# Another order of VectorE's small operations in the edge stage, and the packed row scaled by GpSimd

### What is the reference?

```python
h = (x @ W.T).reshape(n, H, D)                       # H = 8, D = 32
s_src = jnp.einsum('nhd,hd->nh', h, a_src)
s_dst = jnp.einsum('nhd,hd->nh', h, a_dst)
attn = s_src[:, None, :] + s_dst[None, :, :]
attn = attn + adj_matrix[:, :, None] * We[:, 0] + be
mask = (adj_matrix > 0)[:, :, None]
attn = jnp.where(mask, attn, -jnp.inf)
attn = jax.nn.leaky_relu(attn, ALPHA)
attn = jax.nn.softmax(attn, axis=1)
h_out = jnp.einsum('ijh,jhd->ihd', attn, h).reshape(n, H * D)
return h_out + x @ Wr.T + br
```

### What does the change do?

The scaling of the packed row (`scale` with its third group) moves from VectorE to GpSimd, ahead of the eighth gather of the tile two further on. TensorE waits for it with a semaphore of its own. The order of `pack` and `soften` steps on VectorE is another.

```diff
--- before.py
+++ after.py
@@ -41,6 +41,7 @@
 PRE = 3
 SOFT = 11
 SUM_AT = 5120
+SCALE_AT = 8
 EXC = 2
 PER_P = 8
 X_FIRST = 6
@@ -576,7 +577,7 @@
                 taken, spare_col_done, gone_back, given = sem("taken"), sem("spare_col_done"), sem("gone_back"), sem("given")
                 folded, counted, compared = sem("folded"), sem("counted"), sem("compared")
                 self_in = [sem(f"self_in{n}") for n in range(NEARS)]
-                negated, merged_raw = sem("negated"), sem("merged_raw")
+                negated, merged_raw, packed_scaled = sem("negated"), sem("merged_raw"), sem("packed_scaled")
                 scanned, decoded, columns_done, scored = sem("scanned"), sem("decoded"), sem("columns_done"), sem("scored")
                 resid_in = [sem(f"resid_in{r}") for r in range(RESIDS)]
                 x_stored = [sem(f"x_stored{r}") for r in range(RESIDS)]
@@ -655,7 +656,10 @@
                             u, n = tile % 2, tile % NEARS * SLOTS
                             wait(pe, added, tile - 1)
                             for g, (k0, k1) in enumerate(GROUPS):
-                                pe.wait_ge(near_scaled, tile * NG + g + 1)
+                                if k0 < DENSE:
+                                    pe.wait_ge(near_scaled, tile * (NG - 1) + g + 1)
+                                else:
+                                    pe.wait_ge(packed_scaled, tile + 1)
                                 for k in range(k0, k1):
                                     by = ident[:] if k < DENSE else owner[:, tile % 4, :]
                                     mm = pe.matmul(p_o[u][:], by, near[:, n + k, 0:C], start=k == 0, stop=k == SLOTS - 1)
@@ -721,7 +725,7 @@
 
                         def exponentials(tile):
                             act.wait_ge(soft, tile * SOFT + 6)
-                            wait(act, near_scaled, (tile - 1) * NG)
+                            wait(act, near_scaled, (tile - 1) * (NG - 1))
                             nc.scalar.activation(w[:, tile % 2, :, :], z[:], ACT.Exp).then_inc(exped, 1)
                         count_edges(0)
                         sum_edges(0, 0)
@@ -739,19 +743,31 @@
                     def _(pool):
                         nc.gpsimd.memset(near[:], 0.0).then_inc(cleared, 1)
                         pool.wait_ge(cleared, 1)
-                        for tile in range(NT):
-                            n = tile % NEARS
-                            pool.wait_ge(columns_done, tile + 1)
-                            for g, (k0, k1) in enumerate(GROUPS):
-                                wait(pool, summed, (tile - NEARS) * NG + g + 1)
-                                for k in range(max(k0, 1), k1):
-                                    if k == DENSE:
-                                        pool.wait_ge(spare_col_done, tile + 1)
-                                    by = column[:, tile % 3, k:k + 1] if k < DENSE else spare_col[:, tile % 2:tile % 2 + 1]
-                                    pool.indirect_dma_start(
-                                        out=near[:, n * SLOTS + k, :], out_offset=None, in_=node_table,
-                                        in_offset=bass.IndirectOffsetOnAxis(ap=by, axis=0),
-                                        bounds_check=N - 1, oob_is_err=False).then_inc(near_in[n], 16)
+                        def scale_packed(tile):
+                            at = tile % NEARS * SLOTS + DENSE
+                            pool.wait_ge(soft, (tile + 1) * SOFT)
+                            scale_rows(nc.gpsimd, near[:, at:at + 1, 0:C], spare_w[:].unsqueeze(1), 1).then_inc(packed_scaled, 1)
+
+                        def gather(tile, k, by, signal):
+                            pool.indirect_dma_start(
+                                out=near[:, tile % NEARS * SLOTS + k, :], out_offset=None, in_=node_table,
+                                in_offset=bass.IndirectOffsetOnAxis(ap=by, axis=0),
+                                bounds_check=N - 1, oob_is_err=False).then_inc(signal, 16)
+                        for tile in range(NT + 2):
+                            if tile < NT:
+                                signal = near_in[tile % NEARS]
+                                pool.wait_ge(columns_done, tile + 1)
+                                for g, (k0, k1) in enumerate(GROUPS[:-1]):
+                                    wait(pool, summed, (tile - NEARS) * NG + g + 1)
+                                    for k in range(max(k0, 1), k1):
+                                        if k == SCALE_AT and tile >= 2:
+                                            scale_packed(tile - 2)
+                                        gather(tile, k, column[:, tile % 3, k:k + 1], signal)
+                                wait(pool, summed, (tile - NEARS + 1) * NG)
+                                pool.wait_ge(spare_col_done, tile + 1)
+                                gather(tile, DENSE, spare_col[:, tile % 2:tile % 2 + 1], signal)
+                            else:
+                                scale_packed(tile - 2)
 
                     @block.vector
                     def _(dve):
@@ -918,13 +934,13 @@
                                 v.tensor_tensor(spare_w8[:], chosen8, p_give[u].rearrange("p (k h) -> p k h", h=H), ALU.mult).then_inc(soft, 1)
                             elif n == 10:
                                 dve.wait_ge(soft, at + 10)
+                                wait(dve, packed_scaled, tile)
                                 v.tensor_reduce(spare_w[:], spare_w8[:].rearrange("p k h -> p h k"), AX.X, ALU.add).then_inc(soft, 1)
 
                         def scale(tile, g):
                             u, b, (k0, k1) = tile % 2, tile % NEARS * SLOTS, GROUPS[g]
-                            dve.wait_ge(soft, tile * SOFT + (9 if k0 < DENSE else 11))
-                            weight = w[:, u, k0:k1, :] if k0 < DENSE else spare_w[:].unsqueeze(1)
-                            scale_rows(v, near[:, b + k0:b + k1, 0:C], weight, k1 - k0).then_inc(near_scaled, 1)
+                            dve.wait_ge(soft, tile * SOFT + 9)
+                            scale_rows(v, near[:, b + k0:b + k1, 0:C], w[:, u, k0:k1, :], k1 - k0).then_inc(near_scaled, 1)
 
                         def add(tile):
                             dve.wait_ge(summed, (tile + 1) * NG)
@@ -945,11 +961,25 @@
                                 prefold(i + 1)
                             if i + 2 < NT:
                                 negate_self(i + 2)
-                            for n in range(6):
-                                if scans:
-                                    pack(i, n)
-                                if softens:
-                                    soften(i - 2, n)
+                            if softens:
+                                soften(i - 2, 0)
+                            if scans:
+                                pack(i, 0)
+                                pack(i, 1)
+                                pack(i, 2)
+                            if softens:
+                                soften(i - 2, 1)
+                                soften(i - 2, 2)
+                                soften(i - 2, 3)
+                            if scans:
+                                pack(i, 3)
+                                pack(i, 4)
+                            if softens:
+                                soften(i - 2, 4)
+                            if scans:
+                                pack(i, 5)
+                            if softens:
+                                soften(i - 2, 5)
                             if scans:
                                 pack(i, 6)
                                 score_edges(i)
@@ -964,7 +994,6 @@
                                 scale(i - 2, 1)
                                 soften(i - 2, 9)
                                 soften(i - 2, 10)
-                                scale(i - 2, 2)
                             if i == NT:
                                 compare()
```

### What does the profiler show before the change?

The page is one execution under the profiler, slowest core; times in us unless marked ns, Lnnn a source line. Parts: engine busy times, 40 slices in busy tenths (PEclk is TensorE's granted clock), DMA queues, the critical chain, the costliest instruction groups (busy, mean ns, idle before and its releaser), DMA issues. The chain is left out here.

```text
span 1913.4 us, 24257 instructions
## 1 busy us (share of the span) xinstructions
PE 1642.5 (86%) x5844; PEld 1000.9 (52%) x5844; DVE 1528.3 (80%) x4417; ACT 1268.4 (66%) x1824; POOL 1073.6 (56%) x916
## 2 busy tenths in 40 slices
PE   7997788988999999999988989965878798953898
PEld 6883455555555555555555555552333354532777
DVE  5664899999999999999999999977899989616122
ACT  2336988888898888888888888803767668621000
POOL 2333777777777777777777777735235384300620
PEclk9998999999999999999999999977999999976899
DMA  7676898888898889989898888725243131130476
GB/s 198 192 265 242 334 348 339 330 325 336 342 338 326 334 337 348 343 319 342 326 349 335 333 326 335 261 55 174 75 161 99 67 97 53 53 136 1 132 205 184
DMA packets 150089, 463.78 MB, mean 242 GB/s; under 512 B 33530, under 2 KB 103439, under 8 KB 141526
## 3 DMA queue, kind: packets, MB, share of 16 engines
q1 hardware_dynamic: 105730, 369.34, 51.2%
q0 software_dynamic: 33792, 83.86, 14.4%
q10 hardware_dynamic: 10448, 9.26, 1.4%
HBM read 428.84 MB, written 51.65 MB: 251 GB/s over the span
## 5 line engine op out<-in xcount | busy, mean ns | idle before, releaser
L751 POOL DMA_INDIRECT near<-node_table,column x576 | 725.8, 1260 | 289.5 <-issue 151.5
L719 ACT ACTIVATE seen<-adj 128x5120 bf16<-128x5120 f32 (+1 forms) x128 | 462.0, 3609 | 2.0
L714 ACT ACTIVATE seen<-adj 128x8192 bf16<-128x8192 f32 x64 | 450.0, 7031 | 15.5 <-PEq L332 9.4
L644 PE MATMUL p_f<-adj,fold_diag 128*128 128x512 f32 x768 | 393.3, 621 | 11.8 <-PEq L332 9.2
L644 PE MATMUL p_f<-half,fold_diag 128*128 128x512 f32 x640 | 302.0, 603 | 0.0
L661 PE MATMUL p_o<-near,ident 128*128 128x256 f32 x1280 | 294.2, 386 | 3.1 <-DVE near L566 3.1
L661 PEld LDWEIGHTS p_o<-near,ident 128*128 128x128 f32 x1280 | 248.2, 194 | 65.0 <-issue 32.4
L1301 ACT ACTIVATE ex<-logit,top 128x64 f32<-128x64 f32 x528 | 176.0, 337 | 46.1 <-DVE top L1228 46.0
L1467 POOL TENSOR_TENSOR slice_sum<-slice_sum,sw 128x512 f32<-128x512 f32 x65 | 84.2, 1295 | 191.1 <-DVE sw L1238 179.8
L566 DVE TENSOR_TENSOR near<-near,w 128x1280 f32<-128x1280 f32 x128 | 185.2, 1488 | 2.2
L644 PEld LDWEIGHTS p_f<-half,fold_diag 128*128 128x128 f32 x640 | 118.5, 193 | 126.9 <-issue 126.9
(11 more groups left out here) (316 smaller groups left out, 2615.8 us busy)
## 6 DMA issues: line engine op xcount, KB each, us to landing
adj<-in_adj SPq DMA_DIRECT2D x64, 4096.0 KB
slice_weights_t<-sw_t SPq DMA_DIRECT2D x66, 256.0 KB, 2.0
big<-slice_weights_t SPq DMA_DIRECT2D x66, 256.0 KB, 3.0
near<-node_table,column POOLq DMA_INDIRECT x576
node_table<-row_out SPq DMA_DIRECT2D x64, 132.0 KB, 3.5
resid<-residual_rows SPq DMA_DIRECT2D x64, 132.0 KB, 3.2
near<-node_table SPq DMA_DIRECT2D x64, 132.0 KB
x_rows<-resid SPq DMA_DIRECT2D x64, 128.0 KB, 2.2
```

Of the source, the lines that this page charges most:

```text
L644: mm = pe.matmul(p_f[u][:, side * SPAN:(side + 1) * SPAN], fold_diag[:, g * P:(g + 1) * P], src[:, block * SPAN:(block + 1) * SPAN], start ...
L714: nc.scalar.activation(seen[:], adj[:, u, :], ACT.Sign, accum_out=count[:, tile:tile + 1]).then_inc(counted, 1)
L719: nc.scalar.activation(seen[:, at], adj[:, tile % 2, at], ACT.Abs, accum_out=totals[:, part, tile:tile + 1]).then_inc(counted, 1)
L751: pool.indirect_dma_start(out=near[:, n * SLOTS + k, :], out_offset=None, in_=node_table, in_offset=bass.IndirectOffsetOnAxis(ap=by, axis= ...
```

### How long did it take before?

| what | us |
|---|---|
| time, median of 3 runs (lowest to highest) | 1917.5 (1911.75 to 1920.4) |
| the profiled execution's own time | 1915.15 |
| its span in the profile | 1913.4 |
| TensorE matmul, busy | 1642.5 (86%) |
| VectorE, busy | 1528.3 (80%) |
| ScalarE, busy | 1268.4 (66%) |
| GpSimd, busy | 1073.6 (56%) |

### What happened to the run time?

Change in run time: -1.4%.

| what | before | after |
|---|---|---|
| time, median (lowest to highest), us | 1916.08 (1911.75 to 1920.4, 4 runs) | 1888.99 (1881.48 to 1893.97, 4 runs) |
| ratio after to before, 95% interval | | 0.9855 (0.9815 to 0.9896) |
| the profiled execution's own time and its span, us | 1915.15 and 1913.4 | 1888.13 and 1886.3 |
| VectorE busy, us | 1528.3 (80%) | 1530.3 (81%) |
| TensorE matmul busy, us | 1642.5 (86%) | 1637.3 (87%) |

The kernel is 1.4% faster, 27 us. All of it lies in the edge stage: from the first prefold (`half<-adj` on VectorE) to the last one 1075.2 us passed before and 1048.3 us after. The mean spacing of two prefolds between 300 and 1100 us fell from 17.09 to 16.63 us a tile, 0.46 us.

What follows compares the result with a forecast made beforehand. VectorE was taken to set the edge stage's pace, gaining about 0.85 us a tile, with TensorE close behind; 0.82 us a tile was counted over 63 tiles, 52 us, giving 1866 us, 1850 to 1894 in 8 of 10 cases.

Steps and rivals of the forecast that it cites:

- VectorE is the bound, and its one regular wait would go: Edge stage: VectorE, 95% busy, sets the pace; its only regular wait, 0.61 us a tile before `take`, gets filled.
- Filling the wait gains 0.61 us, and the dependences that lie bare in the new order cost 0.1: VectorE's packing: softmax operations fill the 0.61 us wait; first three packing steps, now consecutive, cost an estimated 0.1 us.
- the three steps counted for it: Three softmax operations of 0.33, 0.20 and 0.29 us, placed between the payload and the copy `take` to fill its wait.
- The product's slot is 0.34 us: Packed row's scaling leaves VectorE, freeing the 0.34 us until the next operation starts in the timeline.
- GpSimd has room: GpSimd waits about 2 us a tile for columns; the product costs it 0.73 us and should just fit before TensorE's load.
- TensorE becomes a second bound at 16.0 us, the DMA share goes to 0.95: Edge stage: payload comes 0.3 us later after `spare_dst`; TensorE needs about 16.0 us against VectorE's 16.1, DMA about 0.95.
- Slower, if TensorE waits for the packed row: GpSimd late by a gather or two, TensorE waits about 1.3 us every tile: about 1945 us; slower by over 0.5%: 0.05.

### Why was the prediction right, and which of its terms was wrong?

The kernel became faster, 1889 us against a forecast of 1866, so 27 us of a forecast 52 came. It became faster because VectorE sets the pace of the edge stage and its program per tile became 0.46 us shorter. Two parts shortened it. The product of the packed row left VectorE, and with it most of the delay between the reduction ahead of it and the product: 0.46 us. The new order saved 0.21 us. A collision of VectorE with a gather of GpSimd took 0.19 us back. Each was seen apart, on one chip where the kernel before took 1915.5 us: with the new order alone the kernel took 1904.9 us, with only the product moved to GpSimd 1900.7 us, with the whole change 1893.7 us, and with the change but without the product on any engine 1879.0 us.

- *VectorE is the bound, and its one regular wait would go.* The bound held: VectorE is 97% busy after, and what shortened its program shortened the tile. The idle time before the copy of the packing product, `take`, fell from 21.5 to 0.6 us in 600 us. But `take` still starts 0.04 to 0.08 us behind the end of TensorE's product in every tile, so the wait is covered by other steps rather than gone.
- *Filling the wait gains 0.61 us, and the dependences that lie bare in the new order cost 0.1.* This part of the sum was mis-sized. The stretch from the first packing step to the row maximum shrank by only 0.21 us, so 0.40 us came back. One bare pair shows: behind `take` an independent step started after 0.08 us, and `mask`, which needs `take`, after 0.20. The pair of `ends` and `past` cost nothing, as `past` started 0.19 us after `ends` in both orders. The larger part is that moving steps into the wait freed little where they came from. Of the three steps counted for it, one, the second of `z`, stood behind the payload before as well, ahead of the wait. The first step of `z` stood between `past` and `own`, and `past` ended with a gather (within 0.04 us in 43 of 47 tiles, with either order): it took 0.45 us on average before, where `owner`, of the same operation and shape, took 0.28. From the first packing step to `own` 0.74 us passed with that step of `z` in between and 0.75 us without. From the packing payload to `take`, up to the end of TensorE's product, it was 0.92 us and is 0.76, and from `take` to the row maximum 0.68 and 0.62. This is read from the traces: no run took the gather or the product out of the stretch, or put an independent step back between `take` and `mask`.
- *The product's slot is 0.34 us.* Too small: 0.46 us, since the delay behind the reduction ahead of it shrank as well. Before, 0.29 us passed from that reduction to the product; now the scan, which doesn't need its result, starts after 0.17 us.
- *GpSimd has room.* Right as to its own time: the product took 0.63 us and ended before TensorE needed it. But the prediction asked only whether GpSimd would be late, not whom its later gathers would meet. Before, the tile's last gather ended 0.61 us ahead of `group`. The product and its issue put 0.81 us between two gathers where there had been 0.30, and VectorE comes to `group` 0.46 us earlier in the tile. So a gather still runs when VectorE comes to `group` and `value`, two small decoding steps; they grew from 177 and 168 ns to 370 and 298 and end with the gather, and `shift`, which needs `group`, starts 0.19 us later. Without the product the last gather ended 0.04 us ahead of `group` in the median tile, and the two steps were back at 177 and 168 ns. The Trainium skill says in SBUF — State Buffer, section Who interferes with whom, that VectorE's `tensor_scalar` can take the pair of ports that it shares with GpSimd, and that whichever began first keeps the pair while the other waits. The trace of the change agrees for `group`: it took 0.37 us, up to the gather's end, in all 48 tiles. The kernel with the new order alone does not, and its rows decide: in 18 of its 47 tiles `group` began 0.30 to 0.32 us after a gather and still took 0.18 us, while `gone`, which began about 0.60 us after the gather, was held to its end. So only the last 0.4 us of a gather, as the profile draws it, was seen to hold one of these steps; that the ports are the cause isn't shown.
- *TensorE becomes a second bound at 16.0 us, the DMA share goes to 0.95.* Not reached. TensorE still waited 1.09 us a tile for `spare_dst` with the change (52.3 us, 48 times) and 0.89 us at the shortest tile, 16.42 us, with the DMA share at 0.92. The packing payload ends only 0.14 us later behind `spare_dst` than before (0.98 against 0.84 us in the mean tile), not 0.3. Where TensorE would take over wasn't tried.
- *Slower, if TensorE waits for the packed row.* It didn't happen: between 300 and 1100 us TensorE has no such wait after.

The sum was 0.85 us a tile for VectorE and 0.82 in all; measured were 0.46. The direction and the bound held. Two costs that the sum put too low or not at all, 0.3 us in the new order and 0.19 us of the collision, less 0.12 us more from the product, make most of the difference. The time fell inside the stated range, near its upper end, though the collision was not foreseen.

### What carries over to other kernels?

When steps are moved to fill a wait, look at the place that they leave. A step that ran there while its neighbour was held by something else frees nothing by leaving: here two thirds of the filled 0.61 us came back. Count also for every new pair of neighbours whether the second needs the first (0.12 us for one pair here), and read from the releaser's end, not from the idle time alone, whether a wait is gone. When work moves to an idle engine, don't ask only whether that engine has time; follow what its other operations are pushed into, above all where it gathers while VectorE runs small operations at a fixed point of the tile.

### What did the runs show of the hardware?

A short VectorE operation can be held until a GpSimd gather ends: after the change `group` ended within 0.03 us of a gather's end in 48 of 48 tiles between 300 and 1100 us, and `shift`, which needs it, started 0.19 us later. A running gather alone is not enough: with the new order alone, `group` began 0.30 to 0.32 us into a gather of 1.00 us in 18 tiles and was not held, and `gone`, 0.3 us further on, was, without making the tile longer. It goes the other way too: in the kernel before, the gather that began under VectorE's 2.82 us fold of `adj` (`half<-adj`) ended 0.87 to 0.88 us behind that operation in 47 of 47 tiles, and 46 of these gathers took 2.80 to 2.82 us instead of 1.00. That gather's end is in turn where VectorE's `past` ended, in 43 of the 47 tiles. After the change `group` begins about 0.39 us ahead of a gather's end in each of the 48 tiles. The program ties the two engines together, as GpSimd's first gather of a tile waits for VectorE's `column`; here the collision repeats in every tile.
